# Attention and spline layer: mask loaded from memory, sine products and Newton steps moved, matmuls without a use added, a new order of work

### What does this kernel compute?

```python
x = L0_attn_x                      # (2, 1024, 256) f32
xn = layernorm(x)
x = x + attention(xn) + spline_ffn(xn)

# attention: 16 query heads and 4 key/value heads of 16 channels
q, k, v = xn @ Wq.T, xn @ Wk.T, xn @ Wv.T
q, k = rope(rmsnorm(q) * wq), rope(rmsnorm(k) * wk)
att = 50 * tanh((q . k) / 4 / 50), causal mask before the tanh
y = softmax(att) @ v;  out = y @ Wo.T + bo

# spline_ffn: layernorm again, signs against 64 tile signatures, argmax picks a
# tile of 4 channels for each token, minimum and maximum of each tile over all
# tokens, grid cell, base + slope * position in the cell, into those 4 channels
```

### What does the change do?

The causal mask, which GpSimd built, is computed on the host and loaded by one more transfer on ScalarE's queue. For the first two pairs of tiles ScalarE reports the copy of the projection (`raw_ready`) ahead of the squares. The sine products of tiles 0 and 1 become tasks of their own, ahead of the Newton steps. The Newton steps of pairs 0, 1 and 2 run on VectorE (before: of pair 0; the others on GpSimd). ScalarE copies the transposed queries of tile 1 too. Matmuls without a use (`warm`) are placed at ten points of `PLAN`, those within the units adding zeros to the accumulator, in place of eight ahead of the first key transpose. `PLAN` has a new order throughout, and which units take their exponential at once (`EAGER`) or their tanh in halves (`SPLIT`) is chosen anew. In the diff the rest of `PLAN`, in which tasks move by a few units, is left out.

```diff
 WARM = 14
-REWARM = 8
 POOLED = (1, 2, 3)
-EAGER = (0, 2, 3, 4, 5, 6, 8, 9, 36, 43)
-SPLIT = (35, 38, 39, 40, 41, 42, 44, 45, 48, 49, 50, 51, 52, 53, 56, 57, 62, 63, 64, 69)
+NEWTON_V = (0, 1, 2)
+EAGER = (1, 5, 46, 47)
+SPLIT = (35, 36, 37, 38, 39, 40, 41, 46, 48, 49, 50, 51, 56, 57, 59, 60, 63, 64)
 PLAN = {
-    -1: [("norm_a", 0, 2), ("rstd", 0, 2), ("norm_b", 0, 2), ("turn", 0, 1), ("tables",), ("turn", 1, 1),
-        ("norm_a", 2, 2), ("rstd", 2, 2), ("project", 0), ("project", 1), ("norm_b", 2, 2), ("turn", 2, 2),
-        ("rope_a", 0, 2), ("causal",), ("project", 2), ("rope_n", 0, 2), ("rope_b", 0, 1), ("rope_b", 1, 1),
-        ("project", 3), ("rope_a", 2, 2), ("cross_k", 0, 1), ("cross", 0), ("cross_k", 1, 1)],
-    0: [("norm_a", 4, 4), ("rstd", 4, 4), ("norm_a", 8, 4), ("cross", 1), ("rstd", 8, 4)],
-    2: [("rope_b", 2, 1), ("rope_b", 3, 1), ("cross_k", 2, 2), ("cross", 2), ("norm_b", 4, 4)],
-    3: [("turn", 4, 2), ("project_a", 4), ("project_a", 5), ("slopes",), ("project", 4), ("project", 5),
-        ("rope_a", 4, 2), ("turn", 6, 2)],
-    5: [("drain", 0), ("sums", 0), ("cross", 3), ("base_a", 0), ("project_a", 6), ("project_a", 7), ("project", 6),
-        ("project", 7), ("rope_b", 4, 2)],
-    7: [("cross_k", 4, 2), ("cross", 4), ("norm_a", 12, 4), ("drain", 1), ("suffix", 0, 0)],
...
-    65: [("out_turn", 12)],
-    67: [("out_project", 12), ("out_norm", 13)],
-    68: [("out_turn", 13), ("pick", 1)],
-    70: [("pick_add", 1), ("out_norm", 14), ("out_project", 13), ("pick", 2)],
+    -1: [("norm_a", 0, 2), ("warm", 7, 3), ("rstd", 0, 2), ("norm_b", 0, 2), ("norm_a", 2, 2), ("tables",),
+        ("turn", 0, 1), ("rstd", 2, 2), ("turn", 1, 1), ("project", 0), ("sines", 0, 1), ("warm", 5, 1),
+        ("norm_b", 2, 2), ("project", 1), ("rope_a", 0, 2), ("warm", 2, 9), ("turn", 2, 2), ("project", 2),
+        ("sines", 1, 1), ("rope_n", 0, 2), ("rope_b", 0, 1), ("warm", 3, 3), ("rope_b", 1, 1), ("project", 3),
+        ("cross_k", 0, 1), ("norm_a", 4, 4), ("cross_k", 1, 1), ("rope_a", 2, 2), ("rstd", 4, 4), ("rope_n", 2, 2),
+        ("cross", 0), ("cross", 1), ("warm", 0, 1), ("rope_b", 2, 1), ("rope_b", 3, 1)],
+    1: [("warm", 4, 1), ("warm", 6, 6), ("norm_b", 4, 4)],
+    2: [("cross_k", 2, 2), ("turn", 4, 2), ("cross", 2)],
+    3: [("norm_a", 8, 4), ("rstd", 8, 4), ("project_a", 5), ("project_a", 4), ("slopes",), ("project", 4),
+        ("base_a", 0), ("project", 5)],
+    4: [("drain", 0), ("cross", 3), ("turn", 6, 2)],
+    5: [("project_a", 7), ("rope_a", 4, 2), ("project_a", 6), ("rope_n", 4, 2), ("project", 6), ("project", 7)],
+    6: [("rope_b", 4, 2), ("drain", 1), ("sums", 0), ("norm_a", 12, 4)],
+    7: [("base_b", 0), ("cross_k", 4, 2)],
...
+    61: [("grid_a",), ("out_turn", 12), ("grid_b",), ("out_norm", 13)],
+    62: [("grid_c",), ("pick", 3), ("pick_add", 3)],
+    63: [("out_project", 12)],
+    65: [("pick", 0), ("warm", 10, 4), ("pick_add", 0)],
+    68: [("drain", 14), ("out_turn", 13), ("out_norm", 14), ("pick", 1)],
+    69: [("out_project", 13), ("pick_add", 1)],
+    70: [("out_turn", 14), ("pick", 2)],
+    72: [("warm", 9, 3)],
     73: [("drain", 15)],
-    74: [("out_turn", 14), ("out_norm", 15), ("out_project", 14), ("out_turn", 15), ("pick_add", 2),
-        ("out_project", 15)],
+    74: [("out_project", 14), ("out_norm", 15), ("out_turn", 15), ("out_project", 15), ("pick_add", 2),
+        ("warm", 8, 3)],
 }
...
 def on_act(task):
-    return task[0] == "turn" and task[1] < EARLY or task == ("cross", 0)
+    return task[0] == "turn" and task[1] < EARLY or task in (("cross", 0), ("cross", 1))
...
+        zeros = sb("zeros", [P, P])
         raw = sb("raw", [P, RAW, QKW])
         rot = sb("rot", [P, 2, 2, QKW])
-        sq = sb("sq", [P, 2, QKW])
+        sq = sb("sq", [P, EARLY, QKW])
...
+        def raw_there(engine, t):
+
+            if t < EARLY:
+                engine.wait_ge(raw_ready, t + 1)
+            else:
+                projected(engine, t)
...
+            nc.gpsimd.memset(zeros[:], 0.0).then_inc(zeros_ready, 1)
             nc.gpsimd.memset(spread[:], 0.0).then_inc(padded_ready, 1)
-
-            def build_causal():
-                causal = probs[:, PRING - 1, 0:PACK // P].rearrange("p h q -> p (h q)")
-                link(nc.gpsimd.memset(causal, 0.0))
-                upper = causal[:, 0:R * HALF].rearrange("p (r q) -> p r q", q=HALF)
-                lower = causal[:, R * HALF:PACK].rearrange("p (r q) -> p r q", q=HALF)
-                link(nc.gpsimd.affine_select(out=upper, in_=upper, pattern=[[0, R], [1, HALF]], compare_op=ALU.is_ge,
-                                             fill=HIDE, base=HALF, channel_multiplier=-1))
-                for k in range(2):
-                    half = lower[HALF * k:HALF * k + HALF]
-                    link(nc.gpsimd.affine_select(out=half, in_=half, pattern=[[0, R // 2], [1, HALF]], compare_op=ALU.is_ge,
-                                                 fill=HIDE, base=0, channel_multiplier=-1))
-                nc.gpsimd.tensor_copy(causal_bf[:], causal).then_inc(causal_ready, 1)
...
                 if k:
-                    projected(pool, t0 + n - 1)
+                    raw_there(pool, t0 + n - 1)
                 if k == 1:
-                    pool.wait_ge(rot_ready, 1)
+                    pool.wait_ge(rot_ready, 2)
...
-                for i in range(n) if k == 0 else (slice(0, n),):
+                for i in (slice(0, 1), slice(1, 2)) if k == 0 else (slice(0, n),):
                     if k == 0:
-                        projected(pool, i)
-                        i = slice(i, i + 1)
+                        raw_there(pool, i.start)
...
-                if k == 0:
+                if k in NEWTON_V:
                     return
...
+            act.dma_start(causal_bf[:].bitcast(mybir.dt.uint16), causal).then_inc(causal_in, 16)
...
-                    nc.scalar.copy(raw[:, t], bank[:, 0:QKW])
-                    if t >= 2:
-                        act.wait_ge(ssq_ready, 1)
-                    ins = nc.scalar.activation(sq[:, t % 2], bank[:, 0:QKW], ACT.Square)
+                    nc.scalar.copy(raw[:, t], bank[:, 0:QKW]).then_inc(raw_ready, 1)
+                    ins = nc.scalar.activation(sq[:, t], bank[:, 0:QKW], ACT.Square)
                     if t % 2:
                         ins.then_inc(sq_ready, 1)
...
-                    pe.wait_ge(causal_ready, 1)
+                    pe.wait_ge(causal_in, 16)
...
+            def stay_warm(n, u):
+
+                if u < LAG:
+                    for _ in range(n):
+                        nc.tensor.matmul(oacc[:, 0, 0:P], masked[:], masked[:], start=True, stop=True)
+                    return
+                v = u - LAG
+                s = UNITS[v][0] if v < NU - 1 else NT - 2
+                if v >= NU - 1:
+                    pe.wait_ge(oacc_read, NT - 1)
+                assert v >= NU - 1 or v != LAST[s]
+                pe.wait_ge(zeros_ready, 1)
                 for _ in range(n):
-                    nc.tensor.matmul(banks[1][:, 0:P], masked[:], masked[:], start=True, stop=True)
-
-            def do(task):
+                    nc.tensor.matmul(oacc[:, s % 2, 0:P], zeros[:], masked[:], start=False, stop=False, skip_group_check=True)
+
+            def do(task, u):
                 kind = task[0]
+                if kind == "warm":
+                    stay_warm(task[2], u)
...
-                        stay_warm(REWARM)
...
-            stay_warm(WARM)
+            stay_warm(WARM, -1)
...
             def rope_a(t0, n):
 
                 k, m = ROPES.index(("rope_a", t0, n)), n * HG
-                projected(dve, t0 + n - 1)
-                if k and k not in POOLED:
-                    sines(t0, n)
+                if t0 >= EARLY:
+                    projected(dve, t0 + n - 1)
+                    if k not in POOLED:
+                        sines(t0, n)
                 dve.wait_ge(sq_ready, k + 1)
-                i = t0 % 2
+                i = t0 if t0 < EARLY else 0
                 V.tensor_reduce(ssq[:, k % 2, 0:m], sq[:, i:i + n].rearrange("p n (h d) -> p (n h) d", d=D), X, ALU.add)\
                     .then_inc(ssq_ready, 1)
 
             def sines(t0, n):
 
-                k, half = ROPES.index(("rope_a", t0, n)), D // 2
+                k, o = group(t0)
+                half = D // 2
                 heads = raw[:, t0 % RAW:t0 % RAW + n].rearrange("p n (h d) -> p n h d", d=D)
-                tv = tmp[:, k % 2, 0:n].rearrange("p n (h d) -> p n h d", d=D)
+                tv = tmp[:, k % 2, o:o + n].rearrange("p n (h d) -> p n h d", d=D)
                 for w, (h0, h1) in enumerate(((0, H), (H, HG))):
                     for lo, hi in ((0, half), (half, D)):
                         sin = tab[:, t0 % TB:t0 % TB + n, 1, w:w + 1, lo:hi].broadcast_to([P, n, h1 - h0, half])
                         last = V.tensor_tensor(tv[:, :, h0:h1, lo:hi], heads[:, :, h0:h1, D - hi:D - lo], sin, ALU.mult)
```

(103 more changed lines are left out.)

### What does the profiler show before the change?

How to read it: one execution, slowest core, us unless ns; L and a number is a source line. 1 busy time by engine, 2 the same in 40 slices (tenths; PEclk the granted TensorE clock), 3 DMA queues, 4 the chain that set the end, 5 groups by cost and what they waited for, 6 DMA issues and landing times.

```text
span 301.6 us, 9681 instructions
## 1 busy us (share of the span) xinstructions
PE 255.5 (85%) x4112; PEld 159.1 (53%) x4134; DVE 179.8 (60%) x453; ACT 254.5 (84%) x181; POOL 164.1 (54%) x279
## 2 busy tenths in 40 slices
PE   8848779978999798979979999999986987759863
PEld 7433445544665454545536666666643656436552
DVE  2695563683753495566594978878364545634403
ACT  1514857697999989999999899989999999999970
POOL 6748338898391614386488899504246030372660
PEclk9987999999999999999999999999999999999978
DMA  5700000000000003410414066004400000001121
GB/s 157 278 13 3 3 9 7 7 2 2 3 2 7 3 2 70 93 24 3 60 34 91 6 91 93 7 2 89 93 4 2 2 0 4 0 2 72 72 75 67
DMA packets 25278, 11.72 MB, mean 39 GB/s; under 512 B 21842, under 2 KB 23956, under 8 KB 25236
## 3 DMA queue, kind: packets, MB, share of 16 engines
q1 hardware_dynamic: 24804, 10.88, 16.2%
q10 hardware_dynamic: 432, 0.23, 0.3%
HBM read 3.24 MB, written 2.10 MB: 18 GB/s over the span
## 4 chain that ended last, share of the span: by engine, by line
ACT 46%; PE 38%; issue 8%; DVE 6%; DMA 1%; POOL 0%; ACTq 0%; DVEq 0%
ACT probs L694 21%; ACT probs L676 15%; ACT probs L690 10%; PE oacc L803 7%; PE scores L744 7%; PE bank L906 3%; PE bank L840 2%; PE scores L750 2%; PE scores L754 2%; PE bank L851 2%; PE scores L758 1%; DMA xs<-x 1%; PE bank L892 1%; PE bank L834 1%; PE scores L772 1%
## 5 line engine op out<-in xcount | busy, mean ns | idle before, releaser
L676 ACT ACTIVATE probs<-probs 128x2048 f32<-128x2048 f32 (+1 forms) x72 | 131.2, 1831 | 0.2
L694 ACT ACTIVATE probs<-scores 128x2048 f32<-128x2048 f32 (+1 forms) x52 | 93.4, 1797 | 20.8 <-PE scores L758 10.4
L803 PE MATMUL oacc<-probs,val 128*32 128x128 f32 x1792 | 61.7, 280 | 2.4 <-ACT probs L676 2.4
L803 PEld LDWEIGHTS oacc<-probs,val 128*32 128x32 f32 x1792 | 46.6, 111 | 29.7 <-issue 23.7
L744 PE MATMUL scores<-qT,kT 32*128 32x512 f32 x224 | 31.9, 640 | 9.9 <-ACT probs L694 9.8
L690 ACT ACTIVATE probs<-scores 128x1024 f32<-128x1024 f32 (+1 forms) x40 | 37.4, 996 | 2.2 <-PE scores L766 1.9
L766 PE MATMUL scores<-qT,kB 128*128 128x512 bf16 x90 | 26.3, 381 | 13.6 <-ACT probs L694 6.4
L637 POOL TENSOR_TENSOR big<-chosen,delta 128x256 f32<-128x256 bf16 x16 | 9.3, 614 | 28.5 <-DVE delta L1336 28.5
L522 POOL TENSOR_TENSOR sq<-raw 128x640 f32<-128x640 f32 x6 | 7.6, 1270 | 26.5 <-DVE raw L1165 23.8
L1232 DVE TENSOR_TENSOR osum<-bank,suffix 128x272 f32<-128x272 f32 x16 | 7.1, 441 | 19.7 <-PE bank L892 19.7
L766 PEld LDWEIGHTS scores<-qT,kB 128*128 128x128 bf16 x112 | 8.0, 97 | 20.4 <-ACT probs L694 10.2
(11 more groups left out here) (187 smaller groups left out, 508.5 us busy)
## 6 DMA issues: line engine op xcount, KB each, us to landing
xs<-x SPq DMA_DIRECT2D x3, 512.0 KB, 4.9
out<-xs SPq DMA_DIRECT2D x3, 512.0 KB, 2.9
xs<-x SPq DMA_DIRECT2D x2, 256.0 KB, 4.2
val_low<-val SPq DMA_DIRECT2D x16, 32.0 KB, 1.8
out<-xs SPq DMA_DIRECT2D x4, 128.0 KB, 2.1
wproj_sb<-wproj SPq DMA_DIRECT2D x1, 384.0 KB, 4.3
wo_sb<-wo SPq DMA_DIRECT2D x1, 256.0 KB, 4.3
vec<-vectors SPq DMA_DIRECT2D x1, 136.0 KB, 6.2
```

What stands on the lines that cost most here:

```text
L676: nc.scalar.activation(pr, pr, ACT.Exp, scale=SOFT_CAP).then_inc(exp_done, 1)
L694: nc.scalar.activation(pr, sc, ACT.Tanh, scale=SCORE_SCALE).then_inc(tanh_done, 2)
L803: last = nc.tensor.matmul(acc, val[:, kt, g, :], probs[:, u % PRING, R * g + r, :], start=False, stop=(u == LAST[s]), skip_group_check=True)
```

### What were the times without the change?

| | before |
|---|---|
| time, median of 3 runs | 304.95 us (302.72 to 307.8) |
| profiled execution: its time, its span | 303.18 us, 301.6 us |
| TensorE busy | 255.5 us (85%) |
| VectorE busy | 179.8 us (60%) |
| ScalarE busy | 254.5 us (84%) |
| GpSimd busy | 164.1 us (54%) |
| mean granted TensorE clock | 0.981 of full |
| granted TensorE clock from 20 to 25 us, from 25 to 30 us | 0.51, 0.80 |
| first tanh starts | 26.13 us |
| ScalarE busy from 60 to 280 us | 211.65 of 220 us |
| `rope_b` of tile 2 waits for the root on GpSimd (L554), until | 2.80 us, until 30.53 us |

### What happened to the run time?

The kernel now needs 3.3% less time.

The changed kernel takes 293.98 us (median of 4 runs, 291.82 to 294.13), the kernel before 303.86 us over the same comparison (4 runs, 302.72 to 307.8). The ratio is 0.967, with a 95% interval of 0.9595 to 0.9745: 9.9 us or 3.3% faster.

A forecast was written before the change was run, and what follows sets the result against it. The prediction took ScalarE's tanh and exponential to bound the kernel from 60 to 280 us. Terms of 2.2, 2, 1 and 0.8 us summed to 6 us, giving 298.8 us, 8 times in 10 between 292 and 304.5 us.

The forecast's parts named there:

- Ahead of the first tanh: Path up to the first tanh: sine products 0.5 us, first unit's matmuls 1.2 us, transposes and order 0.5 us; about 2.2 us won.
- The clock: First unit's mask and score matmuls: spare matmuls keep TensorE busy and so at a higher clock, some 1.2 us won.
- Gaps just behind the first tanh: ScalarE's waits for scores, 10.4 and 9.0 us: Newton off GpSimd and tiles 2 and 3 rotated earlier win 2 us.
- The way in which the change could have lost: Pair 1's Newton chain, 3.9 us on VectorE, delays tiles 2 to 5; ends at 308 us; slower by over 2%: 0.06.
- The middle: From 60 to 280 us, ScalarE busy 211.65 of 220 us: moved tasks and halves priced at 1 us won.
- The tail: Last 11.6 us, TensorE clock 0.79: spare matmuls ahead of it and an earlier turn of tile 14 win about 0.8 us.

### Why was the prediction right, and where its sum was off?

**The main cause.** The kernel became 9.9 us faster (303.86 to 293.98 us) because ScalarE, which does tanh and exponential of all 72 units and bounds the kernel, starts 3.0 us earlier (first tanh at 26.13 and 23.14 us), waits 6.1 us less afterwards (17.3 and 11.2 us) and has 1.0 us less work (247.87 and 246.85 us). Two parts, each run with the other left as before, show it. The new list of tasks up to unit 7, with what belongs to it, made the kernel 1.65% faster (ratio 0.9835) with everything from unit 8 on as before; its lead was 5.6 us at unit 8, 4.3 us at unit 9, and unchanged at every later gap. The rest is the order of tasks from unit 8 on together with the choice of which tanh are halved and which exponentials taken at once. In the profiles it took 6.5 us off the time between first tanh and last exponential behind the new start, and 4.2 us behind the old start, with the old list up to unit 7 (one profile; the four executions took 298.62 to 306.36 us, too far apart for a ratio).

**Ahead of the first tanh: right in mechanism, 3.0 us instead of 2.2 us.** The prediction moved one tile's sine products off the path and gave the first unit's matmuls full clock. Both are there: the sine products on the path take 0.61 instead of 1.04 us, from the square sums to the rotation it is 4.32 instead of 5.86 us, and the first mask and score matmuls take 0.65 and 0.64 instead of 1.28 and 1.17 us. Not foreseen was the mask: GpSimd had built it 7 us before it was read, so it looked free, but beside it VectorE's instructions were slower. With the mask back on GpSimd in the changed kernel this stretch was 4.97 us, so 0.65 us of the gain is the mask's. The Trainium skill, in GPSIMD Engine Reference, section 1 (Specifications), says that GpSimd shares its interfaces to SBUF with VectorE and that they contend when a VectorE instruction has two inputs in SBUF. The trace agrees: such a Newton step takes 0.20 us alone and 0.53 us beside the mask's cast (14.71 to 15.21 us on GpSimd, the step 14.74 to 15.27 us). In the changed kernel one beside GpSimd's share of the rotation of the next pair (23.42 to 24.95 us) takes 1.58 us. Both steps end 0.06 us after GpSimd's instruction:

```profile
23.43 1.58 DVE L1015 SCALAR_TENSOR_TENSOR newton_v<-newton_v 128x40 f32<-128x40 f32 x1
25.04 0.20 DVE L1016 SCALAR_TENSOR_TENSOR newton_v<-newton_v 128x40 f32<-128x40 f32 x1
```

**The clock: right in effect, wrong in cause.** The prediction gave the spare matmuls the 1.2 us of the first unit's faster matmuls. With all that the change placed taken out, TensorE still had a granted clock of 1.00 from 20 to 25 us (0.51 before) and the first tanh came at 22.57 us. Ahead of the first mask matmuls TensorE had waited 2.14 and then 2.29 us for VectorE in the kernel before, and the clock fell between the two (1.00 from 19 to 20 us, 0.57 from 20 to 21 us); without spare matmuls, but in the new order, the waits are 1.36 and 0.99 us. That the shorter waits kept the clock is the likeliest reason, but was not tried by itself. The whole kernel without spare matmuls took 294.82 us, a ratio of 0.9684 beside 0.967: their own worth can't be resolved.

**Gaps just behind the first tanh: right.** The prediction took 2 us from the waits for scores. Ahead of units 1 to 8 they fell from 9.4 to 7.3 us. The rows that the prediction took the 2 us from are of the whole span, though, and without the wait ahead of the first unit they fell by 5.1 us (14.0 to 8.9 us); the other 3 us belong to the middle, below. That the Newton steps of the second and third pair left GpSimd is needed for the gain here. With them back there VectorE waited 8.62 us for the root, went on with tile 2 at 30.48 instead of 27.14 us, and ScalarE waited 1.2 us longer ahead of unit 3 and 1.4 us longer ahead of unit 8. That kernel took 296.67 us; part of the difference is a lower TensorE clock ahead of unit 1, which nothing ties to the Newton steps. The way in which the change could have lost, a Newton chain in VectorE's strict order that holds up tiles 2 to 5, did not come about: on VectorE the chain took from 22.46 to 27.14 us, 4.7 us in place of the 8.62 us for which VectorE else stood idle.

**The middle: the term that was mis-sized.** The prediction priced the moved tasks and halves at 1 us, as an afterthought, since ScalarE was busy 211.65 of 220 us from 60 to 280 us. But half of the 8.35 us left idle there could be won, and so could some work of ScalarE's own, which the prediction had as left alone. Behind the tanh of unit 8 the waits fell from 7.9 to 3.9 us. The run with the new order and choice behind the old start has 4.4 us there, so this part hardly needs the new start. Measured from first tanh to last exponential the order and choice are worth 4.2 us behind the old start and 6.5 us behind the new one. Of the second, 1.2 us is a wait ahead of unit 9 that only came up where the old list was joined to the new start. The gain comes from order and choice together and from neither alone. Behind the same new start the time from first tanh to last exponential was 264.65 us with both old, 267.35 us with the new order alone, 269.76 us with the new choice alone, and 258.15 us with both. The kernel with the new choice on the old order was no faster than the kernel before (304.51 us, ratio 1.0037). Part of it can be placed: with the new order, taking the exponentials of units 8 and 9 at once as before brought waits of 3.2 us ahead of units 10 to 12, where the changed kernel has 0.3 us, and below unit 35 nothing else differs. Which task or unit makes each of the other gaps was not isolated. That a halved tanh frees half of the scores earlier, and that this helps only where TensorE has nothing else ahead of these scores in its order, fits the gaps but is argued, not shown.

**The tail: wrong in sign.** The prediction took 0.8 us off it for spare matmuls and an earlier turn of tile 14; it became 1.5 us longer in the profile. The reason is the clock. In the profile of the changed kernel the value matmuls of the last unit take 1.91 us, in that with the second and third pair's Newton steps on GpSimd, with the same tail and the same spare matmuls, 1.08 us. Of the changed kernel:

```profile
281.35 1.91 PE L804 MATMUL oacc<-probs,val 128*32 128x128 f32 x32 [0.72 <-ACT probs L677]
283.18 1.94 PE L919 MATMUL bank<-wo_sb,yT 128*128 128x256 f32 x4
```

Of the one with Newton steps on GpSimd:

```profile
284.64 1.08 PE L804 MATMUL oacc<-probs,val 128*32 128x128 f32 x32 [0.72 <-ACT probs L677]
285.65 1.13 PE L919 MATMUL bank<-wo_sb,yT 128*128 128x256 f32 x4
```

The tails are 11.31 and 9.1 us, with a granted clock of 0.70 and 0.83 over them. The new tail without spare matmuls, in a profile with 0.91, is 9.1 us too, and the old tail with 0.93 is 9.04 us. So in these profiles neither the new order of the tail nor its spare matmuls are worth anything, and whether the clock holds differs between executions of nearly the same program: it fell with the spare matmuls in two profiles (11.3 and 11.1 us, the second with the mask on GpSimd) and also in one without them and with the old tail (10.7 us, clock 0.66). The Trainium skill, in TensorE: Matmul & The Clock Gate, Part 1, has the clock at one of two levels by how busy the array has been of late. The rows show the two levels, 1.00 up to the waits for the last exponentials (1.57 and 0.72 us) and 0.50 from 282 to 284 us behind them. But the kernel in which the clock held has the same two waits, so they alone don't tell why it fell; that stays open.

**In sum.** The forecast of 298.8 us (292.0 to 304.5) had the direction and held the time (304.95 less 6.0 is 298.95 us, so it takes off 0.15 us more than its terms). In spans its sum of 6.0 us stands against 9.0 us: 0.8 us more at the start, 0.2 us more up to unit 8, about 4.4 us more in the middle (5.4 instead of 1 us: waits from 7.9 to 3.9 us, 1.0 us less work of ScalarE and 0.4 us in shorter gaps), and 2.3 us less in the tail. That the total came out within 3 us owes something to the tail, whose error went against that of the middle.

### What carries over to other kernels?

- A bounding engine that is 96% busy over 220 us still stands idle for 8 us there, and half of that could be won here, more than ahead of the first tanh: sum the gaps of every stretch before pricing a new order at "a little".
- An order of work and the knobs that were fitted to it (which operations are halved or taken at once) are one change. Take them over together or not at all: behind the new start each alone lost 2.7 and 5.1 us here, both together won 6.5 us.
- Work on an idle engine is not free by being early: look at what runs beside it on the engine that bounds that stretch.

### What did the runs show of the hardware that was not expected?

- A lead was kept within 0.02 us over 130 us: gaps at 72.30, 109.32 and 199.74 us came back, of the same length, at 67.99, 105.01 and 195.41 us with the new start and the old rest.
- Spare matmuls did not decide the clock where it mattered. Without them it was 1.00 in the first unit. With them it fell in the tail in the profile of the changed kernel (0.50 from 282 to 284 us) and held in that of a nearly equal one (1.00 from 285 to 287 us), behind the same waits of 1.57 and 0.72 us; the tail was 2.2 us longer for it.
- A VectorE step of 0.20 us on 40 elements took 1.58 us beside a GpSimd instruction of 1.53 us that had started 0.01 us earlier, and 0.53 us beside one of 0.50 us: both steps ended 0.06 us after it.
